# ScalarE issues the keys' two padding transfers of a pipelined attention kernel

### What does this kernel compute?

```python
q = (xq @ Wq + bq).reshape(B, Lq, nh, dh)
kv = (xkv @ Wkv + bkv).reshape(B, Lkv, 2, nh, dh)
scores = jnp.einsum('bqhd,bkhd->bhqk', q, k) / jnp.sqrt(jnp.float32(dh))
attn = jax.nn.softmax(scores, axis=-1)
out = jnp.einsum('bhqk,bkhd->bqhd', attn, v).reshape(B, Lq, H)
x_q + (out @ Wp + bp)
...
x = x + g_sa * (_attend(q, k, v) @ sa_proj_w + sa_proj_b)
x = x + (_attend(q, k, v) @ ca_proj_w + ca_proj_b)
h = jax.nn.gelu(xm @ fc1_w + fc1_b, approximate=True)
x = x + g_ff * (h @ fc2_w + fc2_b)
```

### What was edited?

`pad_k` moves from SP's program to ScalarE's, where it stands between `kq_copy` and `exps`. ScalarE waits for its own key copies and for the last reader of the tile, as SP did, and issues both transfers on its own queue. `pad_q` and everything else stays.

```diff
@@ sync
-            def pad_k(slot, n, l):
-                sp.wait_ge(k_copied[l], n + 1)
-                after(sp, st_done[l], n)
-                dst, src = kp[l], k32[slot % 2]
-                sp.dma_start(dst[:, 0:KT, :].bitcast(F32), src[:, :, :]).then_inc(k_padded[l], 16)
-                sp.dma_start(dst[0:P - HD, KT:C4, :].bitcast(F32), src[HD:P, :, :]).then_inc(k_padded[l], 16)
...
                 if task_b(slot):
                     pad_q(slot, *task_b(slot))
-                    pad_k(slot, *task_b(slot))
@@ scalar
+            def pad_k(slot, n, l):
+                act.wait_ge(k_copied[l], n + 1)
+                after(act, st_done[l], n)
+                dst, src = kp[l], k32[slot % 2]
+                nc.scalar.dma_start(dst[:, 0:KT, :].bitcast(F32), src[:, :, :]).then_inc(k_padded[l], 16)
+                nc.scalar.dma_start(dst[0:P - HD, KT:C4, :].bitcast(F32), src[HD:P, :, :]).then_inc(k_padded[l], 16)
...
                 if task_b(slot):
                     kq_copy(slot, *task_b(slot))
+                    pad_k(slot, *task_b(slot))
                 if task_d(slot):
                     exps(slot, *task_d(slot))
```

### Where does the old version spend its time?

One profiled execution on the slowest core, in us unless ns is written; L12 is line 12 of the kernel. 1 busy time (PEld: TensorE's weight loads), 2 busy tenths in 40 slices (PEclk: granted clock), 3 DMA queues, 4 the chain that ended last, 5 costly groups with the idle time before them and its releaser, 6 DMA issues.

```text
span 1951.5 us, 60904 instructions
## 1 busy us (share of the span) xinstructions
PE 1862.3 (95%) x23754; PEld 1594.5 (82%) x23754; DVE 1470.6 (75%) x2584; ACT 1270.8 (65%) x2687; POOL 579.6 (30%) x988
## 2 busy tenths in 40 slices
PE   6689999999999999999999999999999999999986
PEld 5578888888888888888888888888888888888865
DVE  3468887887888788778788887877777877777642
ACT  2347766767676676767677666766766766766642
POOL 2222333332233333223333332333333332232210
PEclk8789999999999999999999999999999999999978
DMA  5333333333333333333333333333333333333210
GB/s 207 108 110 110 112 102 106 120 99 107 112 113 108 104 114 99 108 111 112 105 108 115 99 107 112 112 105 105 112 98 107 113 100 105 111 99 101 88 40 25
DMA packets 205564, 206.40 MB, mean 106 GB/s; under 512 B 50976, under 2 KB 188128, under 8 KB 205152
## 3 DMA queue, kind: packets, MB, share of 16 engines
q1 hardware_dynamic: 191664, 172.85, 29.1%
q0 software_dynamic: 13616, 29.65, 4.4%
HBM read 69.49 MB, written 11.80 MB: 42 GB/s over the span
## 4 chain that ended last, share of the span: by engine, by line
PE 91%; issue 2%; DVE 2%; DMA 2%; ACT 1%; SPq 0%; POOL 0%; ACTq 0%; DVEq 0%; POOLq 0%
PE ps_y L813 20%; PE ps_y L884 13%; PE ps_y L894 12%; PE ps_x L840 10%; PE ps_y L868 9%; PE ps_y L828 8%; PE ps_y L821 8%; PE ps_x L798 6%; PE ps_y L857 3%; DMA qp<-q 2%; PE ps_y L850 2%; DVE nm L649 1%; PE ps_x L748 0%; DVE rsum L641 0%; SPq L340 0%
## 5 line engine op out<-in xcount | busy, mean ns | idle before, releaser
L649 DVE TENSOR_REDUCE nm<-ps_x 128x16 f32<-128x2048 f32 x192 | 440.0, 2292 | 116.2 <-PE ps_x L798 116.0
L547 ACT ACTIVATE prob<-ps_x 128x1024 f32<-128x1024 f32 x384 | 372.4, 1022 | 224.9 <-PE ps_x L840 224.9
L641 DVE RECIPROCAL rsum<-o_sum 128x256 f32<-128x256 f32 x192 | 334.7, 1743 | 15.8 <-DMA o_sum<-att 15.7
L478 POOL DMA_DIRECT2D o_sum<-att x192 | 110.7, 577 | 711.7 <-ACT o_sum L557 698.6
L539 ACT ACTIVATE q<-ps_y,cols 128x128 f32<-128x128 f32 x384 | 120.0, 364 | 247.4 <-PE ps_y L813 247.4
L884 PE MATMUL ps_y<-mlpT,w_fc 128*128 128x128 f32 x2048 | 266.4, 285 | 0.9 <-ACT mlpT L501 0.9
L884 PEld LDWEIGHTS ps_y<-mlpT,w_fc 128*128 128x128 f32 x2048 | 249.0, 199 | 9.3 <-ACT mlpT L501 1.3
L894 PE MATMUL ps_y<-w_fc,hT 128*128 128x256 f32 x1024 | 248.0, 386 | 1.9 <-ACT hT L565 1.5
L840 PEld LDWEIGHTS ps_x<-qp,kp 17*128 17x128 f32 x6144 | 193.2, 190 | 68.6 <-issue 68.4
L840 PE MATMUL ps_x<-qp,kp 17*128 17x128 f32 x6144 | 230.1, 287 | 4.0 <-DVE nm L649 2.8
L813 PE MATMUL ps_y<-xT,w_q 128*128 128x128 f32 x1536 | 227.7, 293 | 3.7 <-ACT cT L501 2.6
(11 more groups left out here) (86 smaller groups left out, 2752.2 us busy)
## 6 DMA issues: line engine op xcount, KB each, us to landing
gate<-gates_scratch SPq DMA_DIRECT2D x64, 512.0 KB, 4.0
qp<-q SPq DMA_DIRECT2D x192, 128.0 KB, 2.5
kp<-k SPq DMA_DIRECT2D x192, 128.0 KB, 2.3
o_sum<-att POOLq DMA_DIRECT2D x384, 64.0 KB, 1.9
qp<-q SPq DMA_DIRECT2D x192, 112.0 KB, 2.7
kp<-k SPq DMA_DIRECT2D x192, 112.0 KB, 2.2
x_in<-in_x SPq DMA_DIRECT2D x64, 128.0 KB, 2.1
c_in<-in_ctx SPq DMA_DIRECT2D x64, 128.0 KB, 2.2
```

Of the source, the lines that this page charges most:

```text
L547: nc.scalar.activation(prob[:, :, 2 * e:2 * e + 2, :], x_of[:, :, 2 * e:2 * e + 2, :], ACT.Exp, scale=SCALE).then_inc(done[l], 1)
L641: nc.vector.reciprocal(flat(rsum[:, :, :]), o_and_sum[:, 1, :]).then_inc(sum_inverted[l], 1)
L649: nc.vector.tensor_reduce(nm[slot % 2][:, 0:H].rearrange("p (c g) -> p g c", g=G), x_of, AX.X, ALU.max, negate=True).then_inc(max_done[l], 1)
```

### What were the times without the change?

| what | before |
|---|---|
| time, median of 3 runs (lowest to highest) | 1949.39 us (1948.55 to 1955.89) |
| profiled execution: its time, its span | 1953.35 us, 1951.5 us |
| TensorE matmuls, busy | 1862.3 us (95%) |
| VectorE, busy | 1470.6 us (75%) |
| ScalarE, busy | 1270.8 us (65%) |
| GpSimd, busy | 579.6 us (30%) |
| chain that ended last, share of TensorE | 91% |
| kp<-k, first and second transfer, issue to landing | 2.3 us, 2.2 us, 192 of each |
| qp<-q, first and second transfer, issue to landing | 2.5 us, 2.7 us, 192 of each |

### What was expected?

TensorE was taken to set the time, busy for 95% of the span. The sum was 1949.4 - 20 (waits removed) + 19 (short-slot stalls) + 10 (long issues) = 1958 us, range 1930 to 1985.

### What happened to the run time?

The edit cost 1.4% of the run time.

The changed kernel took 1975.3 us (median of 4 runs, 1972.9 to 1985.9), the kernel before 1949.85 us in the same runs. The ratio is 1.0138 with a 95% interval of 1.0114 to 1.0161: slower, by 25 us. The profiled execution took 1972.9 us with a span of 1971.0 us, against 1953.35 and 1951.5.

What follows compares the result with a forecast made beforehand.

Steps and rivals of the forecast that it cites:

- The stall in the short slot: In slots without an MLP half, ScalarE's two issues delay exponentials 0.4 us and cT, stalling TensorE 0.3 us: 19 us in 64.
- The long issues: Issues of 1.6 us sometimes fall to ScalarE, each in a short slot costing TensorE about 1 us; 10 us allowed, a guess.
- The gain: Keys issued about 0.7 us sooner on their own queue remove some 20 of 25.4 us of matmul waits ahead of the scores.
- The other side that the prediction named: An issue holds ScalarE far less than SP, leaving only the gain: about 1927 us; faster by over 0.5% had chance 0.27.

### Why the range held and terms of the sum were wrong

**The main cause.** ScalarE's two issues of the keys stand ahead of its exponentials in the short slot, the one of three without an MLP half, and make them 0.44 us late (1.30 us behind the key copies instead of 0.86). TensorE gets the whole of it, in two places: the attention products wait for the second exponential, and the next projections for the copy of cT, the transposed context, which ScalarE makes behind the exponentials. With the keys' transfers of the short slots alone given back to SP the kernel took 1949.5 us, no loss; with those alone on ScalarE it took 1981.61 us, the whole loss. With SP issuing everything and a spare copy that made the exponentials 0.38 us late, it lost 0.77%, or 17 us of the 25. The rest is that its long issues were still SP's: behind a short slot that had one, the next slot kept its 10.41 us, where it took 10.69 with ScalarE issuing. So ScalarE's time is the cause, not the second queue.

**The stall in the short slot: right in kind, too small.** The prediction said that ScalarE has no slack there for two issues, that the exponentials start about 0.4 us late, and that the cT copy then stalls TensorE by 0.3 us, in 64 short slots 19 us. The lateness was right (0.44). The 0.3 came from comparing the end of the cT copy, 1026.69, with the start of the projections, 1026.84. Those 0.15 us are no slack but the handover: after the change cT ends at 1034.68 and the projections start at 1034.83, again 0.15 behind; in the plain short slots of both kernels the median is 0.145 us. There was none to spare, and the plain cycle grew by 7.69 + 10.69 - 7.52 - 10.42 = 0.44 us (medians). In 64 short slots that is 28 us, not 19.

**The long issues: the price nearly right, the count too small.** The prediction allowed 10 us, a guess, for issues of some 1.6 us that fall to ScalarE, at about 1 us for each in a short slot. After the change, a short slot with an issue of over 1 us and the slot behind it took 8.53 + 10.78 us, where plain ones took 7.80 + 10.67: 0.84 us more in the means (one slot of 12.32 us lifts them; the medians differ by 0.76). There were 18 such short slots among 53, so about 21 in 64, and they cost 18 us (estimated from these means).

**The gain: the step that failed.** The prediction took 20 us off because the keys would be issued sooner and the waits ahead of the scores would go, and it set only those 10 us against them. The waits went, from 25.4 us to 0.2, and the time didn't follow. Before, the long issues of SP cost 8.42 + 10.41 - 7.60 - 10.42 = 0.81 us in 18 of 54 short slots, about 17 us in all. Those long issues did not go away: ScalarE had them in as many short slots and at the same price, and they held the exponentials back instead of the keys. So the net of gain and long issues, 10 us off in the forecast, was 1 us more. In a plain short slot there was nothing to gain either, since the projections behind the scores need cT anyway: with one key transfer on ScalarE and one on SP, which delays no exponential, the short slot fell from 7.52 to 7.39 us and the slot behind it rose from 10.42 to 10.57.

**The sum and the range.** With 28 us for the stall and 1 us for the rest the sum gives a loss of 29 us. The trace lost 26.7 us between the 16th and the 181st scores, and the runs lost 25. The kernel after did reach its 13th scores, while the pipeline fills, 5.2 us sooner; but two kernels that leave all transfers to SP reached them 4.4 and 6.1 us sooner too, so that is not clear of the scatter between runs. The forecast of 1958 us was 17 us too low by these two terms, and the measured 1975.3 us lies in its range of 1930 to 1985 only because the range was wide.

**The other side that the prediction named,** that an issue holds ScalarE for far less than SP, so that the kernel gets faster, fell: the keys' two issues took 0.51 and 0.63 us against 0.54 and 0.61. The Trainium skill, page "DMA: Bandwidth & Descriptors", section "Issuing engines are not separate DMA queues", says that issuing from several engines saves only the issuing sequencer's time. The traces agree in that no transfer got faster: the keys' two land in 2.7 and 3.1 us behind their issue on ScalarE's queue, 2.3 and 2.2 us on SP's.

**Left open.** Why some issues take 1.0 to 2.1 us wasn't tried. Nor is it shown why the kernel with one key transfer on each engine is 0.5% faster (1941.24 us, interval 0.3 to 0.7%): its steady slots gained nothing, and its lead of 9.7 us arose before its 13th scores.

### What carries over to other kernels?

Before giving an issue to a compute engine, measure that engine's idle time between the work ahead of the issue and the work behind it, in the tightest stage: here 0.86 us held one issue of half a microsecond (the kernel with one took 1941.24 us, 0.5% faster) and not two (1975.3 us). When you count a removed wait as a gain, look at what the waiting engine needs next; if another producer is ready only at the same instant, the wait only changes its name; and when some issues are long, they move with the transfers to the engine that issues them. Finally, an interval between a producer's end and its consumer's start is slack only if it is longer than the handover seen where the consumer is known to wait.

### What did the runs show of the hardware that was not expected?

- Issues of over 1 us, up to 2.1, where most take 0.5 to 0.6, moved to whatever issued late in a burst. Before, 68 of the 192 first key transfers took over 1 us, third in a row of SP; after, it was none of the 192 first ones, but 61 of the second, and 24 of the queries' second against 5. Among all issues of SP and ScalarE there were 86 before and 90 after. In both kernels they are rare at the start (4 and 1 in the first 250 us) and frequent later (20 and 26 between 1250 and 1500 us).
- In 45 of the 90 after, an issue of the other queue ended within 0.1 us of the long one, as here at 1069.54:

```profile
1067.75 1.79 SPq L341 DMA_DIRECT2D qp<-q  x1
1068.22 1.32 ACTq L540 DMA_DIRECT2D kp<-k  x1
```

  Of the 683 padding issues that took no longer than 1 us only 5 did. The Trainium skill, page "Perfetto Trace Analysis", section "DMA Instruction — HWDGE (DVE, Sync)", says that the profiled time of an issue includes waiting for a descriptor generator that two sequencers share. Two issues that end together fit that, but no run here shows who held it, and sharing between SP and ScalarE does not explain the long issues by itself: in the kernel before, ScalarE issued no transfer and there were 86 of them, and with only the short slots' keys on ScalarE none of 69 ended with an issue of the other queue.
- An issue behind a copy on ScalarE waits for the copy's end and leaves gaps: two issues of 0.51 and 0.63 us delayed the next activation to 1.30 us behind the copies, where a copy that the trace gives as 1.17 us delayed it only to 0.92.
